# Normed-key attention: the first 1024 keys' probabilities turned on VectorE and carried by DMA

**Profile.** How to read it: one execution, slowest core, us unless ns; L and a number is a source line. 1 busy time by engine, 2 the same in 40 slices (tenths; PEclk the granted TensorE clock), 3 DMA queues, 4 the chain that set the end, 5 groups by cost and what they waited for, 6 DMA issues and landing times. The chain is left out here.

```text
span 3839.5 us, 92409 instructions
## 1 busy us (share of the span) xinstructions
PE 3243.1 (84%) x38586; PEld 2291.8 (60%) x38586; DVE 2620.1 (68%) x4531; ACT 1956.7 (51%) x3506; POOL 1276.5 (33%) x844
## 2 busy tenths in 40 slices
PE   7575898999999998766559668999999987999996
PEld 4454656777777776631123345666666665677774
DVE  5424485666666666369977777888888875777763
ACT  1331344555655554359961234666566653445552
POOL 1102204555555553410021236656665641100000
PEclk9686898999999999787868889999999998999997
DMA  1023301000000000720000211121211101000000
GB/s 41 5 72 89 125 1 40 10 1 1 10 1 1 2 1 7 249 76 1 1 5 1 64 54 48 44 61 33 55 55 35 35 22 45 10 20 20 11 2 12
DMA packets 88711, 131.16 MB, mean 34 GB/s; under 512 B 18450, under 2 KB 60106, under 8 KB 87532
## 3 DMA queue, kind: packets, MB, share of 16 engines
q1 hardware_dynamic: 85292, 119.03, 10.9%
q0 software_dynamic: 3008, 6.23, 0.4%
HBM read 86.63 MB, written 10.94 MB: 25 GB/s over the span
## 5 line engine op out<-in xcount | busy, mean ns | idle before, releaser
L2847 POOL TENSOR_TENSOR wide_probs<-wide_probs,wide_factor 128x1024 f32<-128x1024 f32 x128 | 239.8, 1895 | 310.9 <-ACT wide_factor L2808 310.9
L2804 ACT ACTIVATE wide_probs<-wide_ps_s,wide_nm 128x1024 f32<-128x1024 f32 (+1 forms) x256 | 237.4, 927 | 172.0 <-DVE wide_nm L2889 152.3
L175 POOL TENSOR_TENSOR model_Y<-model_Y,model_X 128x512 f32<-128x512 f32 x12 | 15.2, 1270 | 930.0 <-POOLq L66 930.0
L2355 ACT ACTIVATE narrow_probsT<-narrow_ps 128x512 f32<-128x512 f32 (+1 forms) x448 | 220.2, 580 | 133.9 <-PE narrow_ps L2259 131.5
L2884 DVE TENSOR_REDUCE wide_nm<-wide_ps_s 128x1 f32<-128x1024 f32 x128 | 156.0, 1219 | 193.6 <-PE wide_ps_s L2690 193.6
L3993 POOL TENSOR_TENSOR local_turn<-local_turn 128x1024 f32<-128x1024 f32 x96 | 226.8, 2369 | 156.1 <-DVE local_turn L4051 155.3
L2409 DVE TENSOR_REDUCE narrow_part<-narrow_ps 128x1 f32<-128x512 f32 x384 | 242.4, 685 | 45.7 <-PE narrow_ps L2242 42.9
L3202 DVE TENSOR_TENSOR bonds_strain<-peri_in_moved 128x1568 f32<-128x1568 f32 (+15 forms) x128 | 250.4, 2037 | 1.1 <-PEq L66 1.1
L2702 PE MATMUL wide_ps<-model_ident,wide_probs 128*128 128x128 f32 (+1 forms) x1664 | 238.9, 274 | 10.8 <-DVE wide_probsT L2894 9.1
L2242 PE MATMUL narrow_ps<-second_KQ 32*128 32x512 f32 x768 | 242.0, 653 | 1.2 <-ACT second_KQ L2326 1.0
L3256 PE MATMUL bonds_ps<-bonds_act_of,bonds_out 128*32 128x400 f32 (+15 forms) x1024 | 140.3, 674 | 112.8 <-ACT bonds_act_of L3224 112.6
(11 more groups left out here) (652 smaller groups left out, 8345.5 us busy)
## 6 DMA issues: line engine op xcount, KB each, us to landing
moe_w<-in_L_ffn_w SPq DMA_DIRECT2D x62, 512.0 KB, 4.8
local_V<-local_V SPq DMA_DIRECT2D x96, 128.0 KB
e_wqkv<-in_L_ffn_qkv SPq DMA_DIRECT2D x6, 1536.0 KB, 6.7
local_V<-local_V SPq DMA_DIRECT2D x144, 64.0 KB
context_rows<-in_ctx SPq DMA_DIRECT2D x8, 768.0 KB
e_keys<-in_ctx_T SPq DMA_DIRECT2D x6, 800.5 KB, 4.5
e_source<-in_ctx_T SPq DMA_DIRECT2D x4, 800.5 KB, 4.9
second_source<-in_ctx_T SPq DMA_DIRECT2D x4, 800.5 KB, 6.2
```

Source lines behind the costliest of these rows:

```text
L2355: act.activation(probsT[0:high, c % PROBS, h, 0:wide], bank[0:high, 0:wide], ACT.Exp).then_inc(t_taken_act.sem, 1)
L2804: act.activation(probs[:, n % 2, h, lo:hi], ps_s[h][:, 0:hi - lo], ACT.Exp, bias=nm[:, n % 2, h, 2 * half:2 * half + 1], scale=1.0, accum_ ...
L2847: pool.tensor_tensor(v, v, factor[:, n // 4 % 2, j:j + 1].broadcast_to([P, CUT]), ALU.mult).then_inc(lowered[i].sem, 1)
```

**Starting point.**

| what | value |
|---|---|
| time, median of 3 runs | 3849.61 us (3846.64 to 3859.21) |
| profiled execution, span | 3839.5 us |
| TensorE busy, whole span | 3243.1 us, 84% |
| VectorE, ScalarE, GpSimd busy, whole span | 68%, 51%, 33% |
| this stage, 618.3 to 1516.1 us | 897.8 us, 64 units |
| in it: TensorE / VectorE / ScalarE / GpSimd busy | 858.9 / 564.6 / 517.8 / 471.0 us |
| in it: granted clock of TensorE; DMA's share | 1.00; 0.01 |
| DMAs, issue to landing (medians), 256 KB to 800 KB each | 3.3 to 6.2 us; 3.6 us for 256 KB |

**Computes.**

```python
xn = layer_norm(x, g_norm)
q = xn @ Wq
k, v = jnp.split(context @ Wkv, 2, axis=-1)
q, k, v = map(split_heads, (q, k, v))
k = jnp.concatenate([nk, k], axis=2)      # nk, nv: the null key and value
v = jnp.concatenate([nv, v], axis=2)
q = l2norm(q) * q_scale
k = l2norm(k) * k_scale
sim = jnp.einsum('bhid,bhjd->bhij', q, k) * SCALE
attn = jax.nn.softmax(sim, axis=-1)
out = jnp.einsum('bhij,bhjd->bhid', attn, v)
out = out.transpose(0, 2, 1, 3).reshape(b, -1, INNER) @ Wout
return layer_norm(out, g_out)
```

**Modification.** Of the seven turns only the three of the last 578 keys stay with TensorE. Each head's first 1024 lowered probabilities are turned by one VectorE instruction in blocks of 32x32 (event "cross"), into `crossed`. A block then still lies in the wrong group of 32 partitions, so 16 DMAs, each of 32 partitions and 2 KB in each, carry them to `moved` (event "move"), issued by SyncE's queue after both heads' block transposes. The V products of unit n-1 now come in unit n's step, behind turn 2, and take the last five key blocks first and then, after all 16 DMAs have landed, the eight blocks of the first 1024. The second scores of unit n+1 come behind them, and the order on VectorE is block transpose of head 0, maximum of head 0, block transpose of head 1, maximum of head 1. The projections get new slots, part of them behind the second scores. The loads of later batches' source go into the same list.

```diff
@@ -2507,31 +2507,34 @@
     KU = (KC + 1) // 2
 
 
-    TURNS = [((0, 8), (0, 9), (0, 10), (0, 11)), ((1, 8), (1, 9), (1, 10), (1, 11)), ((0, 12), (1, 12)),
-             ((0, 0), (0, 1), (0, 2), (0, 3)), ((0, 4), (0, 5), (0, 6), (0, 7)),
-             ((1, 0), (1, 1), (1, 2), (1, 3)), ((1, 4), (1, 5), (1, 6), (1, 7))]
-    TURN_BY_DVE = (False, True, False, True, True, False, True)
+    TURNS = [((0, 8), (0, 9), (0, 10), (0, 11)), ((1, 8), (1, 9), (1, 10), (1, 11)), ((0, 12), (1, 12))]
+    TURN_BY_DVE = (False, True, False)
+    FC = CUT // P
+    SLOTS = 7
 
     slots = {}
 
     def put(step, slot, *events):
 
         for e in events:
-            slots.setdefault(len(TURNS) * step + slot, []).append(e)
-
+            slots.setdefault(SLOTS * step + slot, []).append(e)
+
+    K_AT, V_AT, KT_AT = (0, 1, 2, 4, 5, 7, 8, 9), (10, 12, 14, 15, 18, 21, 25), (16, 17, 19, 20, 22, 23, 24, 26)
     for s in range(NS):
         a = 4 * s - 5
         making = [("k", s, u) for u in range(KU)] + [("q", s, 0)]
         for i, e in enumerate(making):
-            put(a, i, e)
-            put(a, i + 2, ("sum",) + e[1:] if e[0] == "k" else ("sum", s, 7))
-        put(a + 1, 3, ("root", s, 0))
+            put(a, K_AT[i], e)
+            put(a, K_AT[i] + 2, ("sum",) + e[1:] if e[0] == "k" else ("sum", s, 7))
+        put(a, 12, ("root", s, 0))
         for u in range(KU):
-            put(a + 1, u + 1, ("v", s, u))
+            put(a, V_AT[u], ("v", s, u))
         for u in range(8):
-            put(a + 1, 3 + u, ("scale", s, u))
+            put(a, 12 + u, ("scale", s, u))
         for u in range(8):
-            put(a + 2, 1 + u, ("kt", s, u) if u < KU else ("qt", s, 0))
+            put(a, KT_AT[u], ("kt", s, u) if u < KU else ("qt", s, 0))
+        if s % 4 == 3 and s // 4 + 2 < B:
+            put(a, V_AT[-1], ("load", s // 4 + 2, 0))
         put(a + 10, 6, ("invert", s, 0))
         put(a + 11, 3, ("inv", s, 0))
         put(a + 11, 6, ("wo", s, 0))
@@ -2541,23 +2544,29 @@
         ahead = 0 <= n + 1 < N
         if ahead:
             plan += [("s1", n + 1, 0), ("max1", n + 1, 0)]
-        for t in range(len(TURNS)):
+        for t in range(SLOTS):
             if t == 0:
-                plan += slots.get(len(TURNS) * n, [])
-            if 0 <= n < N:
+                plan += slots.get(SLOTS * n, [])
+            if 0 <= n < N and t < len(TURNS):
                 plan.append(("turn", n, t))
             if t:
-                plan += slots.get(len(TURNS) * n + t, [])
+                plan += slots.get(SLOTS * n + t, [])
             if ahead:
                 plan += {0: [("exp1", n + 1, 0)], 1: [("max1", n + 1, 1)], 2: [("exp1", n + 1, 1)]}.get(t, [])
-        if ahead:
-            plan.append(("s2", n + 1, 0))
-        if 0 <= n < N:
-            plan.append(("pv", n, 0))
-        if ahead:
-            plan += [(kind, n + 1, h) for h in range(2) for kind in ("max2", "exp2", "factor", "lower")]
-        if 0 <= n < N:
-            plan.append(("take", n, 0))
+            if t == 2:
+                if 0 <= n < N:
+                    plan += [("cross", n, 0)]
+                if 0 <= n - 1 < N:
+                    plan.append(("pv", n - 1, 0))
+                if ahead:
+                    plan += [("s2", n + 1, 0), ("max2", n + 1, 0)]
+                if 0 <= n < N:
+                    plan += [("cross", n, 1), ("move", n, 0)]
+                if ahead:
+                    plan += [("exp2", n + 1, 0), ("factor", n + 1, 0), ("lower", n + 1, 0)]
+                    plan += [(kind, n + 1, 1) for kind in ("max2", "exp2", "factor", "lower")]
+                if 0 <= n - 1 < N:
+                    plan.append(("take", n - 1, 0))
 
     RING = 4
     by_dve = lambda e: TURN_BY_DVE[e[2]] if e[0] == "turn" else e[0] in ("qt", "inv", "wo") or (e[0] == "v" and e[2] % 2 == 1)
@@ -2586,7 +2595,9 @@
         V = place.sbuf("V", [P, 2, KC, 256])
         nm = place.sbuf("nm", [P, 2, 2, 3])
         probs = place.sbuf("probs", [P, 2, 2, K])
-        probsT = place.sbuf("probsT", [P, 2, 2, KC, P])
+        probsT = place.sbuf("probsT", [P, 2, 2, KC - FC, P])
+        crossed = place.sbuf("crossed", [P, 2, 4, 2, FC, 32])
+        moved = place.sbuf("moved", [P, 2, 4, 2, FC, 32])
         sums = place.sbuf("sums", [P, 2, 2, 8])
         factor = place.sbuf("factor", [P, 2, 8])
         total = place.sbuf("total", [P, 8])
@@ -2603,6 +2614,8 @@
         exp_done = [place.counter(f"exp_done{h}") for h in range(2)]
         factor_ready = place.counter("factor_ready")
         lowered = [place.counter(f"lowered{h}") for h in range(2)]
+        cross_done = place.counter("cross_done")
+        landed = [place.counter(f"landed{i}", per=256) for i in range(2)]
         made = [place.counter(f"made{i}") for i in range(RING)]
         taken_act = place.counter("taken_act")
         taken_dve = place.counter("taken_dve")
@@ -2645,11 +2658,11 @@
             bank, taken = full(copy, e)
             parts = TURNS[t]
             if t == 2:
-                to = probsT[0:LAST, n % 2, :, KC - 1, :]
+                to = probsT[0:LAST, n % 2, :, KC - 1 - FC, :]
                 src = bank[0:LAST, 0:2 * P].rearrange("p (c q) -> p c q", q=P)
             else:
                 h, c = parts[0]
-                to, src = probsT[:, n % 2, h, c:c + 4, :], bank[:, :].rearrange("p (c q) -> p c q", q=P)
+                to, src = probsT[:, n % 2, h, c - FC:c - FC + 4, :], bank[:, :].rearrange("p (c q) -> p c q", q=P)
             return to, src, taken
 
         def keys_of(kind, n, c):
@@ -2664,10 +2677,17 @@
 
         @block.sync
         def _(sp):
-            for b in range(2, B):
-
-                wait_made(sp, ("v", 4 * (b - 2) + 3, KU - 1))
-                sp.dma_start(source[:, b % 2, 0:S], m.dram["ctx_T"][b]).then_inc(source_in[b % 2].sem, 16)
+            for kind, n, i in plan:
+                if kind == "load":
+                    wait_made(sp, ("v", 4 * (n - 2) + 3, KU - 1))
+                    sp.dma_start(source[:, n % 2, 0:S], m.dram["ctx_T"][n]).then_inc(source_in[n % 2].sem, 16)
+                elif kind == "move":
+                    sp.wait_ge(cross_done.sem, cross_done.nth(2 * n + 2))
+                    if n >= 2:
+                        wait_made(sp, ("pv", n - 2, 0))
+                    for g in range(4):
+                        for to in range(4):
+                            sp.dma_start(moved[32 * to:32 * to + 32, n % 2, g], crossed[32 * g:32 * g + 32, n % 2, to]).then_inc(landed[n % 2].sem, 16)
 
         @block.tensor
         def _(pe):
@@ -2694,10 +2714,7 @@
                 elif kind == "turn":
                     bank, full_up = empty(pe, e)
                     for h in sorted({h for h, c in TURNS[i]}):
-                        if i < 3:
-                            pe.wait_ge(exp_done[h].sem, exp_done[h].nth(2 * n + 2))
-                        else:
-                            pe.wait_ge(lowered[h].sem, lowered[h].nth(n + 1))
+                        pe.wait_ge(exp_done[h].sem, exp_done[h].nth(2 * n + 2))
                     for j, (h, c) in enumerate(TURNS[i]):
                         mm = pe.transpose(bank[0:high(c), j * P:(j + 1) * P], probs[:, n % 2, h, c * P:c * P + high(c)], m.ident[:, :])
                     mm.then_inc(full_up.sem, 1)
@@ -2707,12 +2724,16 @@
                         wait_taken(pe, ("v", s, KU - 1))
                         wait_taken(pe, ("v", s, KU - 2))
                     bank, full_up = empty(pe, e)
-                    wait_taken(pe, ("turn", n, 5))
-                    wait_taken(pe, ("turn", n, 6))
-                    for c in range(KC):
+                    wait_taken(pe, ("turn", n, 1))
+                    wait_taken(pe, ("turn", n, 2))
+                    order = list(range(FC, KC)) + list(range(FC))
+                    for c in order:
+                        if c == 0:
+                            pe.wait_ge(landed[n % 2].sem, landed[n % 2].nth(256, n // 2))
                         for h in range(2):
+                            src = probsT[0:high(c), n % 2, h, c - FC, :] if c >= FC else moved[:, n % 2, :, h, c, :]
                             mm = pe.matmul(bank[64 * h:64 * h + 64, 0:P], V[0:high(c), s % 2, c, 128 * pair + 64 * h:128 * pair + 64 * h + 64],
-                                           probsT[0:high(c), n % 2, h, c, :], start=(c == 0), stop=(c == KC - 1), skip_group_check=True)
+                                           src, start=(c == order[0]), stop=(c == order[-1]), skip_group_check=True)
                     mm.then_inc(full_up.sem, 1)
                 elif kind in ("k", "v"):
                     s, b, quarter = n, n // 4, n % 4
@@ -2888,10 +2909,16 @@
                     dve.drain()
                     dve.tensor_tensor(nm[:, n % 2, i, 2:3], nm[:, n % 2, i, 0:1], nm[:, n % 2, i, 1:2], ALU.min).then_inc(max_ready[i].sem, 1)
                 elif kind == "turn" and by_dve(e):
-                    if i == 1 and n >= 2:
```

(7 more changed lines are left out.)

**Effect.** Slower: a run takes 7.2% more time than it did.

The kernel took 4133.8 us (median of 4 runs, 4106.69 to 4152.3) against 3850.0 us: 1.0724 times as long, 95% interval 1.0687 to 1.0761. The profiled execution's span is 4136.5 us.

The account below looks back on a forecast made before the run. The prediction took a new loop from unit to unit through the 16 DMAs to bound the kernel: 3850.0 us before, plus 240 us for the loop and 10 us for TensorE's clock, gave 4100 us, range 3990 to 4190 us.

Parts of the forecast that it names:

- 133 us of transposes: TensorE in the stage: 16 of 26 transposes a unit leave it, 2.1 us a unit, if nothing else came to bind.
- A loop from unit to unit through the transfers: Second block transpose, 16 DMAs, V products, second scores, maximum, next block transpose: 17.8 us against 14.0, so 240 us more.
- a quick transfer: Even then little won: second maximum, block transpose and second exponentials stand between units' scores, with two or three projections as cover.
- the sum: Forecast cost over the kernel before: 3.8 x 63 = 240 us for transfers between units, plus 10 us for TensorE's clock.
- 10 us for TensorE's clock: TensorE in the stage, then busy about two thirds, may lose some clock; 10 us added for it.

**Why the prediction was right, and where it was not.**

The change cost 284 us (4133.8 against 3850.0 us), and the main cause is the order in which the new work was placed, not its amount. VectorE's block transpose of the second head stood in two loops from unit to unit at once: the 16 DMAs, and so the next V products, waited for it, and it stood between the two heads' second maxima, so that the second exponentials and the next scores came late. The same instructions and DMAs in another order, with both block transposes and the 16 DMAs ahead of the V products, took 3909.3 us; with the V products of the carried keys also moved behind the second scores, the best order tried, 3838.2 us, 0.7% less than before the change.

- **Before the change the stage is bound by TensorE, and 133 us of transposes are there to gain.** Right as a reading, but nothing of it was seen in the changed kernel, and in the best order tried only 27 us (ratio 0.9931).
- **A loop from unit to unit through the transfers, 17.8 us against 14.0.** The loop is there: 9.4 us from the first DMA's start to the last's (9.6 forecast), 2.0 us to land (2.5 forecast), 1.9 us of products, 1.3 us to the maximum, 0.9 us of maximum, 1.25 us of block transpose (1.2 forecast), and under 0.1 us of hand-overs (0.3 forecast). Where its own work ran at full clock it is 16.9 us, so about 0.9 us shorter than forecast. By it alone the time would have been, by this estimate, 3850 + 63 x 2.9 = 4033 us.
- **Little would be won with a quick transfer, since the second maximum, the block transpose and the second exponentials lie open.** Right, but this chain had no term in the sum. With the transfers left out the kernel still took 4039.2 us, 189 us over the one before: at the clock it ran at, this chain is about as long as the other. Two parallel loops are shown by three runs: transfers left out, 4039.2 us; the block transpose moved behind both maxima, 4268.6 us; both edits, 3869.6 us.
- **10 us for TensorE's clock.** This is the term that was mis-sized. Over the stage the granted clock was 0.88. TensorE was busy 875.3 us in it, against 769.4 us with the same instructions in the best order (clock 0.98). The 106 us between go with the lower clock; how much of them lies on the path is not shown for that kernel. Where the transfer loop alone bound, it is shown: with the block transpose moved behind both maxima, a turn took 17.8 to 18.0 us at full clock, which three turns of 63 had, and 20.3 us in the median of all, where the carried products took up to 3.68 us instead of 1.97.
- **Not in the prediction: 0.96 us of VectorE's minimum.** The last step of the second maximum is a minimum of two 128x1 tiles. In 62 of the 128 cases in the changed kernel it took more than 1 us instead of 0.16, since GpSimd was then multiplying the first 1024 probabilities by their factor. With that begun only after both minima, all 128 took 0.16 us, and the kernel without the transfers took 3998.3 us instead of 4039.2.

So the forecast named a loop that is there, but that its 4100 us came near is in part luck: 57 us (63 turns of 0.9 us) too much for the transfer loop made up for much of the 101 us (4134 less 4033) that the second loop and the clock add, for which the sum had 10 us.

One thing stays open. The change also gave the projections new slots, part of them behind the second scores, and no run tried those apart. They are the same in all the kernels above, so they are not what the 224 and 296 us of the two other orders took back; how much they cost of the 106 us (133 less 27) of transposes still not gained is not shown.

On the landing time, the Trainium skill (DMA: Bandwidth & Descriptors, "Anatomy of one DMA — SWDGE (gpsimd) path") gives about 2.0 us of fixed cost for a DMA on GpSimd's path. These were issued from SyncE's queue, another path: their median of 2.0 us for 64 KB is of the same size, but no run here tests that figure.

**What to carry to other kernels.**

When work goes from a full engine to an idle one and comes back by DMA, follow each new result to its first reader in the next round, and put the producer where its engine stands idle before the round's serial chain, never between two links of it. Price all loops, not the longest found first: if two are nearly equal, undoing either alone shows little or makes things worse. An engine at 96% busy also covers other chains, so when its work is taken away, the next limit is what that work hid; move what remains behind the longest wait.

**What the runs showed of the hardware.**

- VectorE's minimum of two 128x1 tiles in SBUF, begun during GpSimd's 128x1024 multiplication in SBUF, ended when that ended: begun at 1133.66, it took 1.12 us and ended at 1134.78, the multiplication at 1132.87 + 1.89 = 1134.76. The reduction from PSUM before it, begun 0.01 us ahead of GpSimd's operation, took 0.72 us all the same. The Trainium skill (SBUF — State Buffer, "SBUF: two separate sides") states an exclusive lock on ports shared by the two engines, which a VectorE operation with two SBUF inputs meets while GpSimd reads SBUF; the trace agrees with it in the 1.12 us and in the release at GpSimd's end.
- VectorE's block transpose of 128x1024 f32 took 1.20 to 1.25 us in all 128 cases of the changed kernel: GpSimd was at work beside 20 of them for over 1 us and beside 28 of them not at all.
- A DMA of 32 partitions with 2 KB in each, SBUF to SBUF, held SyncE's queue for 0.63 us (16 in 10.01 us), and in the best order tried, with 1024 of them in the stage (80 GB/s with all other traffic), TensorE waited 9.7 us for them in all.
- A wait of TensorE of 3.15 us stood ahead of the first scores in 28 units of the changed kernel. In 18 of them the scores took 3.1 to 3.8 us, at a granted clock of 0.50 to 0.61; in the other 10 they took 1.99 us at full clock.
